# Where the spreading products, one fold and the first output tiles of a feed-forward layer stand

### Which function is being tuned?

```python
def _L0_ffn_ref(x, U, V, W1, b1, W2, b2):
    h = jax.nn.relu(jnp.einsum('bsd,de->bse', x, W1) + b1)
    alpha = jax.nn.softmax(jnp.einsum('bse,ek->bsk', h, W2) + b2, axis=-1)
    vx = jnp.einsum('krd,bsd->bskr', V, x)
    uvx = jnp.einsum('kdr,bskr->bskd', U, vx)
    return jnp.einsum('bsk,bskd->bsd', alpha, uvx)
...
x = _layernorm(x + _L0_ffn_ref(x, ...), axis=-1)
x = _layernorm(x + _L1_attn_ref(x, ...), axis=-1)
```

### Which lines change?

The eight spreading products go to banks 4 and 5 in place of 6 and 7. The first two of them stand ahead of the sixth fold, and ScalarE's first two copies ahead of that fold's copy-out. Output tiles 0, 1 and 2 are issued after the sixth, seventh and eighth spreading product; before, all tiles came after all eight, and each tile waited for all eight copies.

```diff
@@ mixing, on TensorE
                 if k < 2:
                     pe.wait_ge(sem("const_p"), 4)
-                    pe.wait_ge(sem("f_alTs"), 1)
-                    pe.wait_ge(sem("fold_out"), 5 + k)
+                    pe.wait_ge(sem("f_alTs"), k + 1)
                 else:
                     pe.wait_ge(sem("f_bc_s"), k - 1)
-                mm(bank[6 + k % 2][:, :], sel_k_rounded[:, c, :], alphaT[:, half * HALF:(half + 1) * HALF],
+                mm(bank[4 + k % 2][:, :], sel_k_rounded[:, c, :], alphaT[:, half * HALF:(half + 1) * HALF],
                    start=True, stop=True).then_inc(sem("f_bc"), 1)
@@ order on TensorE
             weights_by_head()
-            for f in range(4, 6):
-                fold(f)
-            for k in range(8):
+            fold(4)
+            mixing(0)
+            mixing(1)
+            fold(5)
+            low_rank(4)
+            for k in range(2, 5):
                 mixing(k)
-                if 1 <= k < 5:
-                    low_rank(k + 3)
+                low_rank(k + 3)
 
             def out2(i, o):
                 pe.wait_ge(sem("f_vx"), 4 * (i // 4 + 1))
-                pe.wait_ge(sem("f_bc_s"), 8)
                 for c in range(4):
                     last = mm(o, vxa[:, c, i * P:(i + 1) * P], uw[:, c, :], start=(c == 0), stop=(c == 3))
                 return last
 
-            close(2, out2)
+            pe.wait_ge(sem("fold_out"), 6)
+            for k in range(5, 8):
+                mixing(k)
+                final(2, (k - 5,), out2)
+            final(2, range(3, 7), out2)
+            ln_transposes(2, 0)
+            final(2, (7,), out2)
@@ ScalarE
+            def spread_out(k):
+
+                act.wait_ge(sem("f_bc"), k + 1)
+                if k >= 2:
+                    act.wait_ge(sem("f_vx"), k - 1)
+                af(bc_s[:, k % 2, :], bank[4 + k % 2][:, :], ACT.Copy).then_inc(sem("f_bc_s"), 1)
+
             for f in range(6):
...
                     for half in range(2):
                         af(alphaT[:, half * HALF:(half + 1) * HALF], bank[4 + half][0:PAD, :], ACT.Copy
                            ).then_inc(sem("f_alTs"), 1)
-            for k in range(8):
-                act.wait_ge(sem("f_bc"), k + 1)
-                if k >= 2:
-                    act.wait_ge(sem("f_vx"), k - 1)
-                af(bc_s[:, k % 2, :], bank[6 + k % 2][:, :], ACT.Copy).then_inc(sem("f_bc_s"), 1)
+                if f == 4:
+                    spread_out(0)
+                    spread_out(1)
+            for k in range(2, 8):
+                spread_out(k)
             ln_out(2, 0)
```

### Where does the old version spend its time?

One profiled execution on the slowest core, in us unless ns is written; L12 is line 12 of the kernel. 1 busy time (PEld: TensorE's weight loads), 2 busy tenths in 40 slices (PEclk: granted clock), 3 DMA queues, 4 the chain that ended last, 5 costly groups with the idle time before them and its releaser, 6 DMA issues.

```text
span 713.6 us, 12706 instructions
## 1 busy us (share of the span) xinstructions
PE 662.3 (93%) x4586; PEld 516.5 (72%) x4586; DVE 467.6 (66%) x1085; ACT 348.5 (49%) x807; POOL 346.5 (49%) x473
## 2 busy tenths in 40 slices
PE   5989989999899898798999999999999999999994
PEld 5856667856457554556788888878769888888884
DVE  4579868463135599998878777752456665566655
ACT  4656536241511774444979898870353222222224
POOL 5326416341101669355778788752344444455521
PEclk9999999999989899899999999999999999999998
DMA  8000007001003000000000000003001121111001
GB/s 278 1 2 2 2 2 294 1 1 49 0 0 84 2 16 0 2 1 1 1 1 2 3 1 2 1 2 111 17 28 49 41 59 53 45 45 45 1 1 59
DMA packets 10351, 23.31 MB, mean 33 GB/s; under 512 B 2033, under 2 KB 5074, under 8 KB 9906
## 3 DMA queue, kind: packets, MB, share of 16 engines
q1 hardware_dynamic: 10002, 22.24, 9.5%
q10 hardware_dynamic: 288, 0.26, 0.1%
HBM read 21.45 MB, written 1.05 MB: 32 GB/s over the span
## 4 chain that ended last, share of the span: by engine, by line
PE 74%; DVE 17%; ACT 4%; issue 3%; POOL 2%; DMA 1%; POOLq 0%; SPq 0%; DVEq 0%; ACTq 0%
PE psum L445 40%; DVE A L1478 6%; PE psum L1068 4%; PE psum L483 4%; PE psum L1081 4%; PE psum L506 4%; PE psum L844 2%; PE psum L557 2%; PE psum L889 2%; PE psum L599 1%; DVE A L1344 1%; DVE x_tok L1224 1%; DVE stats L1217 1%; PE psum L463 1%; PE psum L563 1%
## 5 line engine op out<-in xcount | busy, mean ns | idle before, releaser
L445 PE MATMUL psum<-parts 128*128 128x256 f32 (+2 forms) x1440 | 246.3, 329 | 8.9 <-DVE parts L1298 7.3
L445 PEld LDWEIGHTS psum<-parts 128*128 128x128 f32 (+1 forms) x1440 | 215.6, 191 | 36.5 <-DVE parts L1298 7.3
L2088 POOL TENSOR_SCALAR probs<-probs,row_rec 128x256 f32<-128x256 f32 x128 | 70.8, 565 | 27.4 <-DVE row_rec L1288 24.4
L2002 ACT ACTIVATE A<-psum 128x512 f32<-128x512 f32 x44 | 26.3, 598 | 115.5 <-PE psum L445 115.5
L1478 DVE TENSOR_TENSOR_SCAN A<-decay,psum 128x256 f32<-128x256 f32 x128 | 75.4, 664 | 6.0 <-PE psum L889 6.0
L1584 DVE TENSOR_TENSOR A<-A,psum 128x512 f32<-128x512 f32 x44 | 30.1, 687 | 70.6 <-ACT A L2002 58.4
L1689 ACT ACTIVATE probs<-probs,neg_max 128x256 f32<-128x256 f32 x128 | 63.7, 500 | 17.4 <-DVE neg_max L1279 17.4
L1279 DVE CUSTOM_DVE_ANT_0 probs<-psum,ctxT 128x256 f32<-128x256 f32 x128 | 48.9, 419 | 22.2 <-PE psum L445 20.5
L445 PE MATMUL psum<-parts,A_rounded 128*128 128x256 f32 x372 | 54.8, 283 | 1.6 <-DVE A_rounded L1420 1.6
L2246 POOL CAST parts<-C 128x512 fp32r<-128x512 f32 x22 | 13.5, 611 | 85.3 <-PE psum L445 74.9
L445 PEld LDWEIGHTS psum<-parts,A_rounded 128*128 128x128 f32 x372 | 48.7, 191 | 2.9 <-DVE A_rounded L1420 2.1
(11 more groups left out here) (250 smaller groups left out, 1288.0 us busy)
## 6 DMA issues: line engine op xcount, KB each, us to landing
C<-in_experts SPq DMA_DIRECT2D x22, 384.0 KB, 3.0
A<-in_w_o SPq DMA_DIRECT2D x1, 2048.0 KB, 12.4
x_tok<-in_x_tok SPq DMA_DIRECT2D x1, 1024.0 KB, 7.2
ctxT<-in_ctxT SPq DMA_DIRECT2D x1, 1024.0 KB, 10.6
A<-in_w_uqT SPq DMA_DIRECT2D x1, 768.0 KB, 6.3
out<-x_tok SPq DMA_DIRECT2D x6, 128.0 KB, 1.8
xT<-in_xT SPq DMA_DIRECT2D x2, 256.0 KB, 4.1
C<-in_wqk SPq DMA_DIRECT2D x1, 512.0 KB, 4.4
```

Source lines behind the costliest of these rows:

```text
L445: ins = mm(o, left[l], right[r], start=first and n == 0, stop=last and n == 2, skip_group_check=True)
L2088: last = pool.tensor_scalar(pr, pr, row_rec[:, u % RING[n], j:j + 1], 1.0, ALU.mult, ALU.mult)
```

### What were the times without the change?

| | before |
|---|---|
| median of 3 executions | 715.25 us (710.79 to 716.66) |
| the profiled execution's own time | 715.68 us |
| its span | 713.6 us |
| TensorE matmuls busy | 662.3 us (93%) |
| VectorE busy | 467.6 us (66%) |
| ScalarE busy | 348.5 us (49%) |
| chain that ended last: TensorE, VectorE, ScalarE | 74%, 17%, 4% |

### Did it help?

Run time stayed within half a per cent, down by 0.45%.

The changed kernel takes 709.23 us (median of 20 executions, 706.67 to 715.16), the kernel before 712.75 us in the same comparison (20 executions). The ratio is 0.9955 with a 95% interval of 0.9937 to 0.9974, so the gain is 3.2 us (1.9 to 4.5) and lies within the 1%.

What follows compares the result with a forecast made beforehand. TensorE was taken to bound the stretch between 188 and 212 us. Front 0.9 + clock 2.9 - tail 0.3 = 3.5 us gained, giving 712.0 us, range 708.0 to 716.0.

Steps and rivals of the forecast that it cites:

- The front's waits: Waits before the second spreading product (0.36 us) and fifth low-rank product (0.73 us) shrink to 0.2 us; 0.9 us gained.
- The clock behind the front: From 191.88 to 202.08 us, low-rank and spreading products return to full clock once TensorE no longer idles; 2.9 us gained.
- behind that idle time the granted clock is 0.50: TensorE's idling before the fifth low-rank product leaves half clock behind it: three rounds take 10.2 us, 7.3 at full clock.
- The tail: Output tiles: tile 2 starts 1.4 us earlier, but its new wait for residual 0 costs 1.7 us of clock; -0.3 us.
- The rival: First slow spell stays, caused by small products, and the new wait brings another as costly; 715.9 us, no separate chance given.

### Why was the prediction right, and where it was not?

The number held: 712.0 us was forecast with a range of 708.0 to 716.0, and 709.23 came; within 1% was given 0.85. A gain of 3.5 us was forecast and 3.2 (1.9 to 4.5) measured. Most of the distance between 712.0 and 709.23 is the starting point: the forecast counted down from 715.25 us, a median of three executions, and twenty gave 712.75.

**The main cause.** The change pays because TensorE spends less of its time at half clock; its shorter waits in one place and its longer work in another cancel. The mean granted clock rose from 0.9838 (30 executions of the kernel before, other ones than the 20 of the comparison) to 0.9877 (20 executions of the change); with the standard errors of the two means that is 0.0039 ± 0.0009, which of about 711 us is 2.8 ± 0.7 us of the 3.2. At equal clock the kernels take nearly equal time: the executions at 0.984 have a median of 712.12 us before (eight; 711.58 with seven more from a second chip) and 712.25 after (six). And the kernel before, with nothing moved but its four short waits filled with 128-row products whose result nobody reads, fell from 712.42 to 708.29 us (ratio 0.9927, 0.9899 to 0.9954) at a mean clock of 0.9898 in place of 0.9829, which is worth 4.9 us by the same estimate, though at full clock the stretch around these waits was no shorter. Of the Trainium skill, "TensorE: Matmul & The Clock Gate", Part 1 ("What's actually happening") says that the slow clock is the default state and that activity releases it; the kernel with filled waits agrees, with its 4.1 us. For the change and for each of six variants of the two kernels, an estimate that adds the lengths read from the traces to the shift of the mean clock comes within 1 us of the measured gain, and always below it: 2.8 us against 3.2 for the change, 4.7 against 4.9 at best.

**The front's waits, 0.9 us forecast: right.** From the product that turns the weights to the fifth low-rank product it took 4.90 us before and 4.04 after, 0.86 less; with the old order of the folds put back, 4.91 again (191.72 - 186.81).

**The clock behind the front, 2.9 us forecast: right in size by luck, wrong in its mechanism.** In the two profiled executions the time from the fifth low-rank product to the sixth spreading product went from 12.11 to 8.94 us. But the step "behind that idle time the granted clock is 0.50", taken as what this wait does in each execution, failed. With the old order of the folds back, TensorE waited 1.32 us at this place and the clock stayed at 1.00 from 192 to 200 us; with a wait stretched to 0.87 us in the changed kernel it stayed at 1.00 too, and the time was 709.37 us, that of the change. The profiled execution of before was one with many half-clock stretches: its mean clock of 0.980 is the lowest that any of 47 executions showed, and 13 of them had it. Nor is what a stretch of the trace gives back what the execution gains: after the change, half-clock stretches stood at 264 to 270 and 320 to 324 us, which had none before, and the two profiled executions differ by 1.89 us in all. The 2.9 us came near the mean over the executions because 0.0039 of clock is worth about as much, not because that stretch is always there.

**The tail, -0.3 us forecast: mis-sized.** The tail runs from the sixth spreading product to the next layer's first projection, and it grew by 0.87 us (19.68 to 20.55). The new wait of tile 2 for residual 0 was seen, with 1.7 us (0.60 + 0.69 + 0.4); it measured 1.81. Tile 2 was to start 1.4 us earlier than before. It started 6.99 us behind the sixth spreading product (207.52 - 200.53), in the kernel before 8.0 us behind it by the forecast's own estimate (212.0 - 203.99): 1.0 us earlier. From tile 2 on, a fall of the clock was to cost 1.7 us; the rest of the tail was 1.9 us longer in this execution, where the clock did fall (40 products took 10.59 us; 8.90 at full clock). But that fall is no rule: with the folds' old order put back and with the stretched wait, the same 1.81 us stood in the trace and the clock stayed at 1.00. Without a half-clock stretch on either side, the old tail lasts 17.99 us and the new one 18.87, so the new order costs 0.88 us: 0.38 more waiting (1.81 against 0.45 + 0.98), and 0.50 because the products take longer in their new order. With residual 0 run ahead of VectorE's eighth product the tail shrinks to 17.14 us, and the kernel takes 707.66.

So 0.86 us gained in front and 0.88 lost in the tail cancel, and the clock remains.

**The rival: 715.9 us if the first slow stretch stays, because the small products cause it, and the new wait brings one as dear.** Neither came as a rule. Twelve of the 20 executions of the change had a mean clock of 0.989 or more, none of 47 before. Whether small products hold the clock less well than full ones was not settled.

What stays open: what in the new order spares the clock. The new front with the old tail raised the mean to 0.9852, the old front with the new tail to 0.9866, each with a part of the gain (ratios 0.9961, 0.9981). The latter did so though its longest wait grew from 1.08 to 1.81 us, and all its waits together from 2.63 (0.36 + 0.73 + 0.46 + 1.08) to 3.13 us (1.32 + 1.81); taking the 1.81 us away altogether raised the clock no further (0.9880). So neither the length of one wait nor their sum explains it. The number of such waits may count: four in the kernel before, two in the changed one, a single one of 0.2 to 0.3 us in the two kernels with the highest means (0.9880, 0.9898). But filling the waits also gave TensorE more work, and all seven edited kernels have a higher mean clock than the kernel before. No run only shifted the work in time and left waits and products alone, so that a mere shift does part of it is not ruled out. One trace of each kernel is too few to count half-clock stretches by place.

### What carries over to other kernels?

Before a half-clock stretch in a trace is priced, look at the mean granted clock of many executions: how many there are differs from one execution of a program to the next, and they can turn up where the change did nothing. What the clock adds to a change is its shift of the mean, here about 0.7 us for each 0.001. If TensorE bounds a stretch with several short waits (here 0.36 to 1.08 us), filling them with products whose result nobody reads is a quick test of how much the clock costs. When tiles are issued between the last producers, look at what their bank waits for: here a residual that stood behind another product in VectorE's queue cost 1.73 us, twice the 0.86 us that the reordering of the front gained.

### What did the runs show of the hardware that was not expected?

The same program had mean granted clocks from 0.980 to 0.987 over 47 executions, and from 0.982 to 0.992 after the change, in steps rather than evenly spread (none of the 20 lay between 0.984 and 0.989), and its time followed. The steps lie about 0.0024 apart; that part of 711 us is 1.7 us, and 1.7 or 3.4 us is what each half-clock stretch in the eight traces loses, but for the one at the kernel's end. The times: 706.67 to 708.25 us at 0.992, 713.79 and 715.16 at 0.982. In "TensorE: Matmul & The Clock Gate", Part 1 ("What's actually happening"), the Trainium skill says that the change of clock depends on when the work falls against a watch that runs free of the kernel; that the same program got such different clocks agrees with it, and no run here shows the watch itself. Five added products, 2.6 us of TensorE time in the trace (0.49 + 0.70 + 0.49 + 0.92), made a kernel 4.1 us faster. A wait of 1.81 us in one piece was followed by half clock in one of three traces that had it.
